# Moving the attention steps of a software-pipelined unit behind its two expert instructions, with a rearranged start and end and the last layer norm's mean taken on its own

### What does this kernel compute?

```python
def block(x, qkv_w, qkv_b, ..., gate_w, gate_bias, eg_w, eu_w, ed_w, sg_w, su_w, sd_w):
    # attention, heads of width 8
    q, k, v = split(x @ qkv_w.T + qkv_b)
    k, v = layernorm(k, kn_g, kn_b), layernorm(v, vn_g, vn_b)
    kv = einsum('bhqd,bhqe->bhde', k, v) / Q * temperature + attn_bias
    att = einsum('bhqd,bhde->bhqe', q, kv) + x
    a = gelu(att @ p1_w.T + p1_b) @ p2_w.T + p2_b + x
    x = plain_layernorm(x + a)
    # experts: top 4 of 8 groups, top 6 of 64, weights normalised
    shared = (silu(x @ sg_w.T) * (x @ su_w.T)) @ sd_w.T
    scores = sigmoid(x @ gate_w.T) + gate_bias
    comb = normalised_top6(scores masked to the 4 best groups)
    h = silu(einsum('th,eih->eti', x, eg_w)) * einsum('th,eih->eti', x, eu_w)
    routed = einsum('eti,ehi,te->th', h, ed_w, comb)
    return plain_layernorm(x + shared + routed)
```

### Which lines change?

1. Tables: most attention steps of ScalarE and VectorE now stand BEHIND a step's two instructions and the Newton steps of the inverse roots are in fewer, longer groups; the first unit has tables of its own, and takes its routing weights at step 4 and not at step 2.
2. The down weights are not centred any more. ScalarE takes the mean of the unit's output (four activations with an accumulator), subtracts it, and squares; before, it only squared and copied.
3. The start: the weight of keys and values is loaded ahead of the rest of the projections; `rows` comes to one partition and TensorE spreads it; the mask matrices, and the lo part of the other projections, are made on GpSimd and no longer on VectorE; the nine pieces are split in halves and come in another order; routing of unit 0 is interleaved with the first four products.
4. The end: the last output is copied, turned, and summed in two halves, and stored by two queues.

```diff
-    PIECES = [(0, 0), (1, 0), (0, 1), (1, 1), (0, 2), (2, 0), (2, 1), (2, 2), (1, 2)]
...
         PE_FIRST_AT = dict(
-            PE_AT, turn_weights=(2, AMID), kv_proj_0=(2, AMID), q_proj=(3, BEHIND))
+            PE_AT, turn_weights=(4, AMID), kv_proj_0=(2, AMID), kv_proj_1=(3, AMID),
+            q_proj=(5, AMID))
         ACT_AT = dict(
             split_x=(0, AHEAD), take_weights=(1, AMID), take_y=(4, BEHIND),
-            square_kv_0=(2, BEHIND), square_kv_1=(3, BEHIND), split_q=(4, AMID),
-            split_kn_0=(10, BEHIND), split_kn_1=(11, BEHIND), square_y=(15, AMID),
-            split_kvm=(14, BEHIND), split_att=(16, BEHIND), gelu=(18, AMID), take_cen=(22, AHEAD),
-            square_cen=(22, AMID), norm_1=(25, AMID), split_xn=(26, AMID), norm_2=(28, AHEAD),
+            square_kv_0=(2, BEHIND), square_kv_1=(3, BEHIND), split_q=(4, BEHIND),
+            split_kn_0=(10, BEHIND), split_kn_1=(11, BEHIND), split_kvm=(15, AMID),
+            sum_y=(14, BEHIND), centre_y=(15, BEHIND), square_y=(16, BEHIND), split_att=(17, AMID), gelu=(18, BEHIND), take_cen=(22, AHEAD),
+            square_cen=(22, BEHIND), norm_1=(25, BEHIND), split_xn=(26, BEHIND),
+            norm_2=(28, AHEAD),
             tanh=(29, AHEAD))
+        ACT_FIRST_AT = dict(
+            ACT_AT, take_weights=(5, AHEAD), square_kv_0=(4, BEHIND), square_kv_1=(6, AHEAD),
+            split_q=(6, BEHIND))
         POOL_AT = dict(
             rest_kn=(10, BEHIND))
         DVE_AT = dict(
-            rest_x=(0, AMID), add_bias_0=(1, BEHIND), add_bias_1=(3, AHEAD),
+            rest_x=(0, AHEAD), add_bias_0=(1, BEHIND), add_bias_1=(3, AHEAD),
             sum_squares_0=(3, BEHIND), sum_squares_1=(4, BEHIND), normalise_kv_0=(8, BEHIND),
-            normalise_kv_1=(10, AMID), rest_kn=(11, BEHIND), rest_q=(12, AHEAD),
-            scale_ktv=(13, BEHIND), add_ktv=(13, BEHIND), rest_kvm=(14, AMID), add_x=(16, AMID),
-            rest_att=(16, BEHIND), split_ffn=(18, BEHIND), rest_xn=(27, AHEAD),
+            normalise_kv_1=(9, BEHIND), rest_kn=(11, BEHIND), rest_q=(12, AHEAD),
+            scale_ktv=(13, BEHIND), add_ktv=(14, BEHIND), rest_kvm=(15, BEHIND),
+            add_x=(16, BEHIND), rest_att=(17, BEHIND), split_ffn=(18, BEHIND), rest_xn=(27, AHEAD),
             scores=(28, BEHIND), pick_groups=(29, BEHIND), mask_scores=(29, BEHIND),
             pick_experts=(30, BEHIND), find_experts=(31, BEHIND), weigh=(32, AHEAD))
-        KV_ROOTS = {(5, AMID): (0, 0), (5, BEHIND): (1, 2), (6, AHEAD): (3, 3), (6, AMID): (4, 4),
-                    (6, BEHIND): (5, 5), (7, AMID): (6, 6), (7, BEHIND): (7, 7),
-                    (8, AHEAD): (8, 8), (8, AMID): (9, 9), (8, BEHIND): (10, 10)}
-        LN_ROOTS = {(22, AMID): (0, 0), (22, BEHIND): (1, 3), (23, AMID): (4, 5),
-                    (23, BEHIND): (6, 6), (24, AHEAD): (7, 9), (24, AMID): (10, 10)}
+        KV_ROOTS = {(5, BEHIND): (0, 2), (6, BEHIND): (3, 5), (7, BEHIND): (6, 8),
+                    (8, BEHIND): (9, 10)}
+        DVE_FIRST_AT = dict(
+            DVE_AT, add_bias_0=(3, BEHIND), add_bias_1=(4, BEHIND), sum_squares_0=(5, BEHIND),
+            sum_squares_1=(6, BEHIND))
+        KV_ROOTS_FIRST = {(6, BEHIND): (0, 2), (7, BEHIND): (3, 6), (8, BEHIND): (7, 10)}
+        HI_FIRST = {2: [0], 3: [], 4: [], 5: [1], 6: [2, 3], 7: [4, 5]}
+        LO_FIRST = {3: [0], 4: [], 5: [], 6: [1], 7: [2, 3], 8: [4, 5]}
+        LN_ROOTS = {(23, BEHIND): (0, 4), (24, BEHIND): (5, 10)}
...
+            kv_cols = slice(KO, KO + 2 * C)
+            sp.dma_start(proj_f[:, kv_cols], proj[:, kv_cols]).then_inc(s_proj, 16)
             sp.dma_start(xt[:, :], x_t[0, :, :]).then_inc(s_x, 16)
+            for c in PROJ_PARTS[1]:
+                sp.dma_start(proj_f[:, c], proj[:, c]).then_inc(s_projr, 16)
...
-            store(NB - 1)
-            sp.wait_ge(s_store, 16 * NB)
+            half = slice(NT // 2 * P, T)
+            sp.dma_start(out[NB - 1, half, :].rearrange("(t p) c -> p t c", p=P),
+                         z_out[:, NT // 2:NT, :]).then_inc(s_store, 16)
+            sp.wait_ge(s_store, 16 * (NB + 1))
...
             pe.wait_ge(s_ones, 1)
-            for _ in range(WARM_ONES):
-                pe.matmul(y_ps[:, 0:P], ones_f[:, :], ones_f[:, :], start=True, stop=True)
+            warm_ones(WARM_ONES[0])
+            pe.wait_ge(s_rows, 16)
+            pe.matmul(gate_ps[0][:, :], ones_f[:, :], rows_1[:, 0:T], start=True, stop=True)
+            pe.matmul(gate_ps[1][:, 0:E], ones_f[:, :], rows_1[:, T:T + E],
+                      start=True, stop=True).then_inc(s_rowp, 1)
+            warm_ones(WARM_ONES[1])
...
-            pe.wait_ge(s_wlo, 5)
+            pe.wait_ge(s_wlo, 2)
...
-            turn_y(NB - 1)
+            for k in range(NT):
+                if k % 2 == 0:
+                    pe.wait_ge(s["zhalves"], k // 2 + 1)
+                tok = slice(k * P, (k + 1) * P)
+                last = pe.transpose(last_z[k // 2][:, tok], z[:, tok], ident[:, :])
+                if k % 2 == 1:
+                    last.then_inc(s["ztail"], 1)
...
-            def square_y(b):
+            def sum_y(b):
                 act.wait_ge(s["zt"], b + 1)
                 for k in range(NT):
                     tok = slice(k * P, (k + 1) * P)
-                    last = act.activation(z[:, tok], A[2][:, tok], ACT.Square,
+                    last = act.activation(z[:, tok], A[2][:, tok], ACT.Copy, scale=-1.0 / C,
+                                          accum_out=neg_mean[:, k:k + 1])
+                last.then_inc(s["zmean"], 1)
+            def centre_y(b):
+                act.wait_ge(s["zmean"], b + 1)
+                wait(act, s_store, 16 * b)
+                for k in range(NT):
+                    last = act.activation(z_out[:, k, :], A[2][:, k * P:(k + 1) * P], ACT.Identity,
+                                          bias=neg_mean[:, k:k + 1])
+                last.then_inc(s["zcopy"], 1)
+            def square_y(b):
+                act.wait_ge(s["zcopy"], b + 1)
+                for k in range(NT):
+                    last = act.activation(z[:, k * P:(k + 1) * P], z_out[:, k, :], ACT.Square,
                                           accum_out=ssq[:, NK + k:NK + k + 1])
...
-                    if step >= HI_LAG:
+                    if first and step in HI_FIRST:
+                        for k in HI_FIRST[step]:
+                            hidden_hi(b, side, k)
...
+            act.wait_ge(s_blank, 1)
+            act.dma_start(rows_1[0:1, :], rows.partition_broadcast(1)).then_inc(s_rows, 16)
             act.dma_start(col[:, :], cols).then_inc(s_cols, 16)
-            act.dma_start(row[:, :], rows.partition_broadcast(P)).then_inc(s_rows, 16)
-            split_x(0)
+            act.wait_ge(s_rowp, 1)
+            act.copy(row[:, 0:T], gate_ps[0][:, :])
+            act.copy(row[:, T:T + E], gate_ps[1][:, 0:E]).then_inc(s_row, 1)
...
             for step in range(NS - HI_LAG, NS):
                 hidden_hi(NB - 1, 1, step)
-            take_y(NB - 1)
-            square_y(NB - 1)
+            act.wait_ge(s_down, chunks_done(NB - 1, NS - 1))
...
+                half = slice(i * T // 2, (i + 1) * T // 2)
+                act.copy(z[:, half], y_ps[:, half]).then_inc(s["zhalves"], 1)
+            for k in range(NT):
+                if k % 2 == 0:
+                    act.wait_ge(s["zsum"], k + 2)
+                tok = slice(k * P, (k + 1) * P)
+                last = act.activation(z[:, tok], last_z[k // 2][:, tok], ACT.Square,
+                                      bias=neg_mean[:, k:k + 1],
+                                      accum_out=ssq[:, NK + k:NK + k + 1])
+            last.then_inc(s["zsq"], 1)
+            act.wait_ge(s_store, 16 * (NB - 1))
+            for k in range(NT // 2):
+                last = act.activation(z_out[:, k, :], last_z[0][:, k * P:(k + 1) * P],
...
-            rest_piece(0)
-            rest_piece(1)
+            flat = blocks[:, :, :].rearrange("p h d -> p (h d)")
+            def spread(a):
+                return a.to_broadcast([P, P])
+            pool.wait_ge(s_mat, 4)
+            pool.wait_ge(s_cols, 16)
+            pool.wait_ge(s_row, 1)
+            masked_step(pool.tensor_tensor(temp_t[:, :], temp, per_token[:, :], ALU.mult))
+            masked_step(pool.tensor_tensor(tq[:, :], flat, spread(temp_t[:, :]), ALU.mult))
+            pool.tensor_tensor(m_b[:, :].rearrange("p (h d) -> p h d", d=HD), blocks[:, :, :],
+                               att_bias.unsqueeze(1).to_broadcast([P, NH, HD]), ALU.mult)
...
+            masked_step(pool.tensor_tensor(m_1[:, :], m_t[:, :], b_v, ALU.mult))
+            masked_step(pool.tensor_tensor(m_1[:, :], m_1[:, :], spread(tokens[:, :]), ALU.mult))
+            masked_step(pool.tensor_tensor(m_1[:, :], m_1[:, :], m_b[:, :], ALU.add))
+            pool.wait_ge(s_phi, 2)
...
+            for c in PROJ_PARTS[1]:
+                last = pool.tensor_tensor(proj_lo[:, c], proj_f[:, c], proj_hi[:, c],
```

(185 more changed lines are left out.)

149 lines of the change are left out of this document (74 added, 75 removed).

### What does the profiler show before the change?

The page is one execution under the profiler, slowest core; times in us unless marked ns, Lnnn a source line. Parts: engine busy times, 40 slices in busy tenths (PEclk is TensorE's granted clock), DMA queues, the critical chain, the costliest instruction groups (busy, mean ns, idle before and its releaser), DMA issues.

```text
span 712.1 us, 11325 instructions
## 1 busy us (share of the span) xinstructions
PE 673.6 (95%) x3049; PEld 543.5 (76%) x3049; DVE 619.9 (87%) x1253; ACT 424.6 (60%) x867; POOL 457.5 (64%) x287
## 2 busy tenths in 40 slices
PE   7797999999999999989999999999999999999995
PEld 6576788777887778876887778877788768888883
DVE  5887999889888998879988898879988899895684
ACT  4355557565765567645775557655676547755653
POOL 4646677557765576646675567655766577667772
PEclk8998999999999999999999999999999999999999
DMA  5420000000000000100001000100000000000000
GB/s 214 132 87 1 0 16 1 1 1 1 0 31 1 0 1 1 31 0 0 0 1 29 0 0 0 30 2 0 1 0 30 0 0 0 15 1 1 0 16 15
DMA packets 7156, 11.88 MB, mean 17 GB/s; under 512 B 576, under 2 KB 4672, under 8 KB 7104
## 3 DMA queue, kind: packets, MB, share of 16 engines
q1 hardware_dynamic: 6816, 11.04, 4.6%
q10 hardware_dynamic: 288, 0.30, 0.1%
HBM read 9.25 MB, written 2.10 MB: 16 GB/s over the span
## 4 chain that ended last, share of the span: by engine, by line
PE 59%; POOL 15%; issue 13%; DVE 9%; ACT 2%; DMA 1%; DVEq 0%; POOLq 0%; SPq 0%; ACTq 0%
POOL work L806 15%; PE y_ps L331 6%; PE y_ps L333 6%; PE y_ps L332 6%; PE gate_ps L331 5%; PE gate_ps L332 5%; PE up_ps L331 5%; PE gate_ps L333 5%; PE up_ps L333 5%; PE up_ps L332 5%; PE a_ps L331 1%; PE a_ps L333 1%; PE a_ps L332 1%; DVE hid_lo L902 1%; DVE work L887 1%
## 5 line engine op out<-in xcount | busy, mean ns | idle before, releaser
L806 POOL TENSOR_TENSOR work<-work,comb 128x512 f32<-128x512 f32 x255 | 412.4, 1628 | 215.4 <-DVE work L887 211.3
L902 DVE TENSOR_TENSOR hid_lo<-work,hid_hi 128x512 fp32r<-128x512 f32 x264 | 255.9, 970 | 0.0
L587 ACT ACTIVATE work<-gate_ps 128x512 f32<-128x512 f32 x248 | 149.2, 602 | 154.1 <-PE gate_ps L333 153.2
L887 DVE TENSOR_TENSOR work<-work,up_ps 128x512 f32<-128x512 f32 x248 | 169.1, 682 | 47.4 <-ACT work L587 27.9
L597 ACT CAST hid_hi<-work 128x512 fp32r<-128x512 f32 x264 | 163.6, 620 | 23.4 <-POOL work L806 22.1
L331 PE MATMUL y_ps<-hid_hi,moe_hi 128*128 128x512 f32 x264 | 106.8, 405 | 6.6 <-ACT hid_hi L597 5.6
L333 PE MATMUL y_ps<-hid_hi,moe_lo 128*128 128x512 f32 x264 | 104.4, 395 | 0.0
L332 PE MATMUL y_ps<-hid_lo,moe_hi 128*128 128x512 f32 x264 | 103.3, 391 | 0.0
L331 PE MATMUL gate_ps<-xn_hi,moe_hi 128*128 128x512 f32 x248 | 99.0, 399 | 0.0
L331 PE MATMUL up_ps<-xn_hi,moe_hi 128*128 128x512 f32 x248 | 98.7, 398 | 0.0
L332 PE MATMUL gate_ps<-xn_lo,moe_hi 128*128 128x512 f32 x248 | 98.6, 398 | 0.0
(11 more groups left out here) (180 smaller groups left out, 868.1 us busy)
## 6 DMA issues: line engine op xcount, KB each, us to landing
work<-moe_w_in SPq DMA_DIRECT2D x9, 704.0 KB, 4.1
xt<-x_t_in SPq DMA_DIRECT2D x8, 256.0 KB, 2.7
out<-z_out SPq DMA_DIRECT2D x8, 256.0 KB, 2.2
shared<-proj_in SPq DMA_DIRECT2D x1, 352.0 KB, 3.0
row<-rows_in ACTq DMA_DIRECT2D x1, 288.0 KB, 6.0
col<-cols_in ACTq DMA_DIRECT2D x1, 7.0 KB, 3.2
```

Source lines behind the costliest of these rows:

```text
L587: act.activation(silu[step % S], banks(side, step)[0][:, :], ACT.Silu)\
L806: pool.tensor_tensor(hid[k], hid[k], comb[:, :], ALU.mult).then_inc(s_scaled, 1)
L887: dve.tensor_tensor(hid[slot(side, step)], silu[step % S], banks(side, step)[1][:, :], ALU.mult).then_inc(s_prod, 1)
L902: dve.tensor_tensor(hid_lo[step % S][:, :], hid[k], hid_hi[k][:, :], ALU.subtract)\
```

### What were the times without the change?

| | before |
|---|---|
| median of 3 runs | 711.94 us |
| the profiled execution's own time | 713.85 us |
| its span | 712.1 us |
| TensorE / VectorE / ScalarE / GpSimd busy | 673.6 / 619.9 / 424.6 / 457.5 us |
| TensorE busy in 100 to 200 us / 200 to 300 us, granted clock | 97.97 / 97.90 us of 100, 1.00 in both |
| first residual matmul of each unit (L365), first and last of 8 | 70.7 and 641.5 us |
| TensorE idle before the first routing weights (L473) | 4.0 us, once |
| last expert matmul ends, span ends | 704.0 us, 712.1 us |

### Did it help?

Run time went up by 2.8%.

| | before | after |
|---|---|---|
| median | 711.95 us | 731.81 us (4 runs, 731.23 to 732.82) |
| ratio, with its 95% interval | | 1.0275 (1.0247 to 1.0302): slower |
| span of the profiled execution | 712.1 us | 730.2 us |
| first residual matmul, first and last unit | 70.7 and 641.5 us | 63.3 and 658.5 us |
| that is: start, seven units, end | 70.7 / 570.8 / 70.6 us | 63.3 / 595.2 / 71.7 us |

A forecast was written before the change was run, and what follows sets the result against it. TensorE was taken to bound the units, busy 97.9 of each 100 us. From 711.9 us the sum took 7 for the units, 7 for the start and 0.5 for the end: 697.5 us, range 690 to 706.

The forecast's parts named there:

- the term for the units: Seven units: new tables remove about half of TensorE's 15.1 us idle time, 7 us.
- TensorE's 15.1 us of waits: TensorE idle time in the units: 5.6 us for x_lo, 4.8 for the keys' lo part, 4.7 for hid_hi.
- the new waits that it speaks of: In the units: four extra ScalarE mean activations and later attention steps make some new waits; no size given.
- the named waits: TensorE's unit waits for x_lo, the keys' lo part and hid_hi: 5.6, 4.8 and 4.7 us.
- The strongest way to the other side: Units: mean activations delay hid_hi, longer Newton groups the products, 1.5 us each; start unchanged; 716 us; slower 0.05.
- The start: VectorE loses masks and centring, GpSimd's idle goes, most of TensorE's 4.0 us routing-weight idle is hidden: together 7 us less.
- The end: One reduction and one small scaling join the chain; overlapping halves and a split store take as much away: 0.5 us less.

### Why was the prediction wrong?

The forecast was 697.5 us (690 to 706), faster with a chance of 0.92; the change measured 731.81 us, 2.75% slower.

**The main cause.** In each unit TensorE waits 2.2 us before attend, the product of the queries with the key-value matrix (15.9 us in seven units). It waits for kvm_lo, the lo part of that matrix: a 128x128 subtraction of two SBUF tensors that the change moved to behind hidden_lo of step 15, while TensorE's own place for attend, step 16, stayed. Five of these waits were followed by 3.4 us at half clock, some 1.6 us lost each. Of the lateness 1.1 us is not order but a hold: behind hidden_lo the subtraction starts 0.43 us after GpSimd's scaling and takes 1.35 us, where it took 0.28 us before. Moving that one step ahead of hidden_lo, with all else of the change kept, brought 731.8 down to 715.6 us; putting back the three places of its chain brought 710.1 us. The first of the sums that make the matrix is held in the same way (1.38 us against 0.28); that this makes up the rest of the lateness fits the second of these runs, but no run moved it alone. The SBUF — State Buffer page of the Trainium skill (Who interferes with whom) says that a VectorE tensor_tensor with both inputs in SBUF contends with GpSimd's reads and that issue order decides who blocks. The traces agree, with 0.28 against 1.35 us for kvm_lo and 0.68 against 1.79 us for att_lo, the lo part of attend's result. The products, which read one input from PSUM, took 0.67 to 0.69 us whether a scaling was running at their start (some 115 of them in the kernel after) or not.

**The step that failed** is the term for the units: most steps stand behind the unit's own two instructions, about half of TensorE's 15.1 us of waits go, and the sum takes off these 7 us, with nothing added for the new waits that it speaks of. The seven units became 24.4 us longer. Almost all of the named waits did go: 5.6 us for x_lo, 4.7 us for hid_hi, and all but 0.6 of the 4.8 us for the keys. But 25 us came: 15.9 before attend, 2.4 before project_1, 7.1 before kv_proj. The last shows x_lo's wait moved, not removed: x_lo now stands ahead of the product of step 0, where in four of six units it takes 1.77 us in place of 1.18, and kv_proj waits for that product, which frees its PSUM banks. I took "behind the two" to be harmless, and compared no moved step with the place of its reader on TensorE.

**What I read past.** The row of hidden_lo in the page before, and the same row in the page after:

```profile
L902 DVE TENSOR_TENSOR hid_lo<-work,hid_hi 128x512 fp32r<-128x512 f32 x264 | 255.9, 970 | 0.0
```

```profile
L1038 DVE TENSOR_TENSOR hid_lo<-work,hid_hi 128x512 fp32r<-128x512 f32 x264 | 200.5, 760 | 2.3 <-issue 2.2
```

In the page before its mean is 970 ns, and most of its instructions take 685 ns (median): it took the holds for the steps ahead of it. After the change its mean is 760 ns, VectorE's busy time falls from 619.9 to 571.1 us, and the kernel is slower. hidden_lo lost 55.4 us. By an estimate from the durations above only some 19 us of holds came in elsewhere, on kvm_lo, the first sum of its chain, x_lo and att_lo; but those are the steps that TensorE waits for.

**The strongest way to the other side** was named as the mean's activations and longer Newton groups, at 1.5 us a unit and 716 us. The mean had nothing to do with it: with it left out the kernel took 732.7 us. ScalarE was even waiting 1.81 us for VectorE before its part of the key-value matrix. And the clock, some 8.5 us of the 24.4, was not in the sum at all.

**The start.** Forecast: 7 us less, with GpSimd's last weight piece ended at 54 us. Measured: the first residual matmul came 7.4 us earlier, and the last piece ended at about 55.5 us where it was 60.4. That the number fits is in part luck: some 2.7 us of it are the clock (an estimate: half of the 5.4 us from the end of that idle time to 66.9 us), since in the profiled execution of the kernel before TensorE's clock was at half from 60.1 to 66.9 us, in and behind its 4.0 us of idle time. And it did not last. Behind the first residual matmul TensorE waits 2.3 and 1.5 us for hidden_lo and 0.9 us in two more places, 4.7 us in all, where the kernel before waits 1.1 us up to the same point. The keys' products of the first unit start at 87.6 us against 89.4 us before: 1.8 us won (3.4 us in the run of the changed kernel with the unit tables of before, in which the clock stays up in that stretch). GpSimd's first scalings, of the kernel before and then of the kernel after, show why:

```profile
63.37 1.29 POOL L806 TENSOR_TENSOR work<-work,comb 128x512 f32<-128x512 f32 x1 [2.94 <-ACT comb L602]
```

```profile
62.60 6.71 POOL L903 TENSOR_TENSOR work<-work,comb 128x512 f32<-128x512 f32 x5 [7.16 <-ACT comb L640]
```

The routing weights reach GpSimd only 0.8 us earlier. TensorE comes to its down matmuls 7.4 us earlier, and then waits while GpSimd makes up a row of scalings. No run had the new start by itself.

**The end** costs 1.1 us, where 0.5 us less was forecast: the reduction, its scaling and the four squares with bias take 0.44, 0.18 and 1.51 us on the chain behind the transposes, where the kernel before had 1.15 us of squares.

**In all**, start, end and mean without the tables measure 713.15 us, as before within the interval. The unit tables alone in the kernel before measure 723.2 us. With two of the held subtractions, kvm_lo and att_lo, put ahead of hidden_lo the whole change measures 708.4 us, 0.63% faster than before.

### What carries over to other kernels?

A moved instruction has two checks: where its reader stands in the other engine's order, and what runs beside it when it starts. In a kernel like this one, where GpSimd works on SBUF beside VectorE, a VectorE operation that reads two SBUF tensors and that somebody waits for belongs directly behind the one whose end starts GpSimd, so that it begins before GpSimd does; the operation with slack goes second and takes the hold. Ahead of the product is no such place: that is behind the last step's hidden_lo. A drop in an engine's busy time need not be a gain: what is left of the holds may now stand on an operation with a reader. And a wait that the profile puts down to "issue" may be an ordinary one: look at which input of that matmul was written last.

### What did the runs show of the hardware that was not expected?

- A held 128x128 subtraction took 1.35 us and a held 128x512 one 1.79 us, against 0.28 and 0.68 us free. The excess, 1.1 us in both cases, is a little less than what was left of a GpSimd scaling (1.3 to 1.7 us long) at their start, 1.2 us.
- TensorE's granted clock fell to half for 3.4 us after five of seven waits of 2.2 to 2.6 us in a stream of otherwise back-to-back matmuls, and after none of the waits of 0.5 to 1.5 us from 80 to 700 us in the kernel with kvm_lo moved ahead. In the kernel before it fell after one of two shorter waits, the one of 1.81 us at 305.5 us and not the one of 1.72 us at 471.4 us. After the wait of 2.3 us for hidden_lo in the first unit it fell in two of the six kernels that have it. So the length of a wait alone did not decide it. Each such stretch cost about 1.6 us, nearly as much as the wait itself. The table of Why this matters for your kernels on the page TensorE: Matmul & The Clock Gate of the Trainium skill warns of idle gaps between bursts of matmuls, with a limit that is longer than these waits; the clock fell all the same, so here the measurement decides.
